# GpSimd multiplies first in each iteration, and ranking moves one iteration later with masked scores

## What was changed

- GpSimd's multiplication of tile i-1 comes first in its iteration, ahead of the powers and scatters; the heads that VectorE takes over are counted by the scatters and puts of the iteration before.
- The variance step of VectorE is done for tile i-5 (before: i-4) and stands behind the multiplication by v. Scores are turned, copied and compared one iteration later (tile i-6; the last two tiles stay at i-5), so that all batches but the last are ranked one iteration later.
- The score row of a tile is written masked: TensorE adds a large negative triangle (identity times mask, bf16) to the turned scores of the tile, and once more turns the scores of the tile before without a mask; ScalarE copies both (256 columns). VectorE's separate instruction that counted ties is gone. The place of the turned scores is now in psKV, so the projection of keys and values of the iteration waits for the copy.
- TensorE adds up one more column of comparisons per tile, forms hidden units first in two iterations of a batch, and behind the projections otherwise. ScalarE's order is redone around this; the output rows of tile i-6 (before i-5) are scaled. The plans of the last three batches change.

```diff
-    RANK = 13
+    def compared_in(T):
+        return T + 6 if T < NT - 2 else T + 5
+    def ranked_in(b):
+        return compared_in(TB * b + TB - 1) + 1
...
         if b == B - 2:
-            usual["scatter"] = slots(tiles, r + 1, 3)
-            usual["load"], usual["apply"], usual["gate"], usual["turn"] = r + 3, r + 3, r + 3, r + 4
-            usual["hidden"] = {r + 4: hidden[0:2], r + 5: hidden[2:3], r + 6: hidden[3:5], r + 7: hidden[5:6],
-                               r + 8: hidden[6:8]}
-            usual["rows"] = slots(rows, r + 9, 1)
+            p["scatter"], p["load"] = {r + 1: tiles[0:3], r + 2: tiles[3:]}, r + 2
+            p["apply"] = p["gate"] = p["turn"] = r + 4
+            p["hidden"] = {r + 5: hidden[0:2], r + 6: hidden[2:3], r + 7: hidden[3:5], r + 8: hidden[5:]}
+            p["rows"] = p["square"] = slots(rows, r + 9, 1)
...
         if b == B - 1:
-            usual["hidden"], usual["gate"], usual["rows"] = {r + 5: hidden}, r + 5, slots(rows, r + 6, 1)
+            p["hidden"], p["gate"] = {r + 6: hidden}, r + 6
+            p["rows"] = p["square"] = slots(rows, r + 7, 1)
...
+    def turn_scores(i):
+        for T in due_compare(i):
+            pe.wait_ge(score_ready, T + 1)
+            pe.wait_ge(lat_copied, min(i, NT - 1) + 1)
+            pe.wait_ge(kv_copied, min(i, NT))
+            wait(pe, row_copied, T)
+            if T % TB:
+                pe.matmul(psKV[:, 384:512], row_sb[:, (T - 1) % YR, SCORE:SCORE + 1].broadcast_to([P, P]),
+                          ident[:], start=True, stop=True, is_transpose=True)
+            pe.matmul(psKV[:, 256:384], row_sb[:, T % YR, SCORE:SCORE + 1].broadcast_to([P, P]), ident[:],
+                      start=True, stop=False, is_transpose=True)
+            pe.matmul(psKV[:, 256:384], ident_b[:], hide_b[:], start=False, stop=True).then_inc(row_made, 1)
...
             for i in range(LASTS):       # tensor
                 units = due("hidden", i)
                 if i < NT:
+                    if hidden_early(i):
+                        form_hidden(units)
+                    project(i)
                     turn(i)
+                turn_scores(i)
                 form_rows(i)
                 attention_out(T)         # tile i-4
+                project_values(i)
+                count_beats(i)
+                if i < NT and not hidden_early(i):
+                    form_hidden(units)
                 sum_values(T)            # tile i-3
...
             for i in range(LASTS):       # gpsimd
+                T = tile(i, 1)
+                    pool.tensor_tensor(products(T, 0, hp), ..., ALU.mult).then_inc(qk_pool, 1)
                 T = tile(i, 5)           # power and score, route, scatters, norms
...
-                T = tile(i, 1)
-                    pool.tensor_tensor(products(T, 0, hp), ..., ALU.mult).then_inc(qk_pool, 1)
                 for b, s in due("put", i):
...
-                    dve.tensor_scalar(beats[:, T % 2, 0:(n + 1) * P], score_row[:, 0:(n + 1) * P], own, ...)
-                    dve.scalar_tensor_tensor(out=rank_junk[:], in0=score_row[:, n * P:(n + 1) * P], scalar=own,
-                                             in1=not_before, op0=ALU.is_equal, op1=ALU.mult,
-                                             accum_out=ties[:, b % 2, n:n + 1]).then_inc(compared, 1)
+                    dve.tensor_scalar(beats[:, T % 2, 0:(n + 1) * P], score_row[:, S - (n + 1) * P:S], own, ...,
+                                      accum_out=above[:, b % 2, n:n + 1]).then_inc(compared, 1)
```

More of the change, by code:

```diff
@@ L46, in plan @@
     def plan(b):
-        r = TB * b + RANK
+        r = ranked_in(b)
         tiles, hidden, rows = list(range(TB)), list(range(FT)), list(range(KS))
-        usual = {"route": r + 1, "scatter": slots(tiles, r + 1, 2), "load": r + 4, "apply": r + 5, "gate": r + 5, "turn": r + 6,
-                 "hidden": slots(hidden, r + 6, 2), "rows": slots(rows, r + 10, 1),
-                 "norm": {r + 13: rows[0:2], r + 15: rows[2:4]}, "put": slots(rows, r + 13, 1)}
+        p = {"route": r + 1, "scatter": slots(tiles, r + 1, 2), "load": r + 4, "apply": r + 5, "gate": r + 5, "turn": r + 6,
+             "hidden": slots(hidden, r + 6, 2), "rows": slots(rows, r + 10, 1), "square": slots(rows, r + 11, 1),
+             "norm": {r + 13: rows[0:2], r + 15: rows[2:4]}, "final": {r + 14: rows[0:2], r + 16: rows[2:4]},
+             "put": {r + 14: rows[0:1], r + 15: rows[1:2], r + 16: rows[2:4]}}
@@ L53, in plan @@
         if b == B - 3:
-            usual["rows"] = {r + 10: [0], r + 11: [1, 2], r + 12: [3]}
-            usual["norm"] = usual["put"] = {r + 13: rows[0:3], r + 14: rows[3:4]}
+            p["rows"], p["square"] = slots(rows, r + 10, 2), slots(rows, r + 11, 2)
+            p["norm"] = p["final"] = {r + 13: rows}
+            p["put"] = {r + 14: rows[0:3], r + 17: rows[3:4]}
         if b == B - 2:
-            usual["scatter"] = slots(tiles, r + 1, 3)
-            usual["load"], usual["apply"], usual["gate"], usual["turn"] = r + 3, r + 3, r + 3, r + 4
@@ L69, in plan @@
-        return usual
+            p["scatter"], p["load"] = {r + 1: tiles[0:3], r + 2: tiles[3:]}, r + 2
+            p["apply"] = p["gate"] = p["turn"] = r + 4
+            p["hidden"] = {r + 5: hidden[0:2], r + 6: hidden[2:3], r + 7: hidden[3:5], r + 8: hidden[5:]}
+            p["rows"] = p["square"] = slots(rows, r + 9, 1)
+            p["norm"] = slots(rows, r + 10, 1)
+            p["final"] = p["put"] = {r + 10: rows[0:1], r + 11: rows[1:2], r + 12: rows[2:3], r + 14: rows[3:4]}
+        if b == B - 1:
+            p["scatter"], p["load"], p["apply"], p["turn"] = {r + 1: tiles}, r + 1, r + 4, r + 4
+            p["hidden"], p["gate"] = {r + 6: hidden}, r + 6
+            p["rows"] = p["square"] = slots(rows, r + 7, 1)
+            p["norm"] = p["final"] = p["put"] = slots(rows, r + 8, 1)
@@ L71, in build_layer @@
+        return p
     plans = [plan(b) for b in range(B)]
@@ L78, in due_batch, with due_compare @@
         return [b for b in range(B) if plans[b][stage] == i]
-    def due_square(i):
-        return [(b, s) for b in range(B) for s in plans[b]["rows"].get(i if b >= B - 2 else i - 1, ())]
     def hidden_early(i):
[L86 to L96, removed]
+        return i < NT and bool(due("hidden", i)) and (i - ranked_in(0)) % TB in (7 % TB, 9 % TB)
+    def due_compare(i):
+        return [T for T in range(NT) if compared_in(T) == i]
     LASTS = max(i for p in plans for i in p["put"]) + 1
@@ L145, in build_layer @@
         order_sb = sb("order_sb", [P, P])
+        after_own = sb("after_own", [P, TB])
+        ident_b = sb("ident_b", [P, P], BF16)
+        hide_b = sb("hide_b", [P, P], BF16)
         minus_half = sb("minus_half", [P, 8])
@@ L293, in _ @@
                     load_xT(T)
-                T = tile(i, 6)
+                T = tile(i, 7)
                 if T is not None:
@@ L322, in project @@
                 wait(pe, q_copied, T)
-                wait(pe, row_copied, T - 6 + 1)
                 if T < 3:
@@ L341, in project_values @@
                 pe.wait_ge(lat_copied, T + 1)
+                wait(pe, row_copied, T - 6 + 1)
                 pe.matmul(psKV[:], latT_sb[:], wup_sb[:], start=True, stop=True).then_inc(kv_made, 1)
@@ L356, in attention_out @@
                 mm.then_inc(attn_made, 1)
-            def turn_score(i):
-                T = tile(i, 5)
-                if T is not None:
+            def turn_scores(i):
+                for T in due_compare(i):
+                    if T == 0:
+                        pe.wait_ge(hiding_ready, 2)
                     pe.wait_ge(score_ready, T + 1)
-                    wait(pe, q_copied, min(i, NT - 1) + 1)
+                    pe.wait_ge(lat_copied, min(i, NT - 1) + 1)
+                    pe.wait_ge(kv_copied, min(i, NT))
                     wait(pe, row_copied, T)
-                    pe.matmul(psQ[:, 384:512], row_sb[:, T % YR, SCORE:SCORE + 1].broadcast_to([P, P]), ident[:],
-                              start=True, stop=True, is_transpose=True).then_inc(row_made, 1)
+                    if T % TB:
[4 more added lines that the diff above has]
+                    pe.matmul(psKV[:, 256:384], ident_b[:], hide_b[:], start=False, stop=True).then_inc(row_made, 1)
             def turn(i):
@@ L425, in sum_values, with count_beats @@
                 mm.then_inc(oT_made, 1)
+            def count_beats(i):
+                for T in due_compare(i - 1):
+                    b, n = divmod(T, TB)
+                    pe.wait_ge(compared, T + 1)
+                    if n == 0:
+                        wait(pe, rank_ready, b)
+                        pe.matmul(psR[:, 0:TB], zeros_b[:], zeros_b[:, 0:TB], start=True, stop=False,
+                                  skip_group_check=True)
+                    for j in range(n + 1):
+                        mm = pe.matmul(psR[:, j:j + 1], beats[:, T % 2, (n - j) * P:(n - j + 1) * P], ones_col[:],
```

(168 more changed lines are left out.)

33 lines of the change are left out of this document (10 added, 23 removed).

## What the kernel has to compute

```
q = x @ Wq + bq;  kv = (x @ Wdown + bdown) @ Wup + bup      # 16 heads x 16, per token
att = softmax(einsum('bthd,btgd->bthg', q, k) / sqrt(16))   # 16 x 16 per token
out = einsum('bthg,btgd->bthd', att, v) @ Wout + bout
x = layernorm(x + out)
scores = x @ w_router;  top_scores, top_idx = top_k(scores, 512)   # per batch
h = gelu(x[top_idx] @ W1 + b1);  processed = h @ W2 + b2           # 256 -> 1024 -> 256
x[top_idx] += sigmoid(top_scores) * processed
x = layernorm(x)
```

## Where the time went without the edit

| what | value |
|---|---|
| time, median of 3 runs | 860.24 us (859.98 to 861.82) |
| the profiled execution: its time, its span | 860.96 us, 859.2 us |
| mean granted TensorE clock | 0.961 |
| busy share: TensorE, VectorE, ScalarE, GpSimd | 88%, 88%, 72%, 81% |
| chain that ended last: TensorE, GpSimd, VectorE, issue, ScalarE | 24%, 18%, 18%, 11%, 10% |

### Profiler output for the unedited kernel

How to read it: one execution, slowest core, us unless ns; L and a number is a source line. 1 busy time by engine, 2 the same in 40 slices (tenths; PEclk the granted TensorE clock), 3 DMA queues, 4 the chain that set the end, 5 groups by cost and what they waited for, 6 DMA issues and landing times.

```text
span 859.2 us, 14805 instructions
## 1 busy us (share of the span) xinstructions
PE 752.2 (88%) x4363; PEld 587.6 (68%) x4363; DVE 754.1 (88%) x863; ACT 619.7 (72%) x2907; POOL 694.3 (81%) x361
## 2 busy tenths in 40 slices
PE   7777877688999999989999899989999899998983
PEld 4566776577667776777677776777677776775652
DVE  8999999899899999899999999999999999894000
ACT  2788776666887699768887688868887788775331
POOL 3678887988688899989989899989989998944513
PEclk9899889887999999999999999999999999999997
DMA  5000000110001111111011101110101111011100
GB/s 174 14 23 28 25 14 26 38 62 14 26 32 38 44 38 38 38 51 44 26 37 38 58 26 40 35 63 32 38 28 35 57 38 34 18 38 50 63 13 24
DMA packets 30328, 33.43 MB, mean 39 GB/s; under 512 B 4850, under 2 KB 27488, under 8 KB 30248
## 3 DMA queue, kind: packets, MB, share of 16 engines
q1 hardware_dynamic: 24874, 23.22, 8.3%
q0 software_dynamic: 4608, 8.48, 2.8%
q10 hardware_dynamic: 766, 0.79, 0.3%
HBM read 15.61 MB, written 21.10 MB: 43 GB/s over the span
## 4 chain that ended last, share of the span: by engine, by line
PE 24%; POOL 18%; DVE 18%; issue 11%; ACT 10%; POOLq 0%; DVEq 0%; ACTq 0%
POOL qk_prod L730 12%; DVE logits L832 10%; PE psF L397 10%; PE psO L420 6%; DVE pv_prod L852 5%; ACT expo L512 4%; POOL chosen_dram L703 2%; PE psQ L335 2%; ACT L512 2%; PE psF L410 2%; ACT hidT L493 1%; POOL out L738 1%; POOL row_sb L681 1%; PE psW L355 1%; DVE psD L843 1%
## 5 line engine op out<-in xcount | busy, mean ns | idle before, releaser
L730 POOL TENSOR_TENSOR qk_prod<-q_sb,kv_sb 128x4096 f32<-128x4096 f32 (+4 forms) x64 | 507.3, 7926 | 20.2 <-ACT kv_sb L539 20.1
L420 PE MATMUL psO<-ident,pv_prod 128*128 128x128 f32 x2048 | 266.9, 290 | 65.4 <-DVE pv_prod L852 65.1
L512 ACT ACTIVATE expo<-logits,neg_max 128x16 f32<-128x16 f32 x1024 | 299.3, 297 | 26.1 <-DVE neg_max L835 25.8
L420 PEld LDWEIGHTS psO<-ident,pv_prod 128*128 128x128 f32 x2048 | 245.5, 150 | 92.3 <-issue 75.6
L852 DVE TENSOR_TENSOR pv_prod<-psD,kv_sb 128x2048 f32<-128x2048 f32 x128 | 287.3, 2285 | 2.2
L832 DVE TENSOR_REDUCE logits<-qk_prod 128x256 f32<-128x4096 f32 x64 | 282.5, 4414 | 7.0 <-issue 6.3
L512 ACT ACTIVATION_READ_ACCUMULATOR expo<-logits,neg_max 128x1 f32 x1024 | 195.2, 191 | 0.0
L397 PE MATMUL psF<-chosenT,w_sb 128*128 128x512 f32 x256 | 116.5, 598 | 2.6 <-ACT hidT L493 1.5
L410 PE MATMUL psF<-w_sb,hidT 128*128 128x256 f32 x512 | 115.4, 379 | 0.0
L410 PEld LDWEIGHTS psF<-w_sb,hidT 128*128 128x128 f32 x512 | 94.8, 190 | 14.8
L681 POOL TENSOR_TENSOR row_sb<-var,minus_half 128x2 f32<-128x2 f32 x64 | 46.2, 722 | 54.4 <-DVE var L909 54.0
(11 more groups left out here) (116 smaller groups left out, 814.5 us busy)
## 6 DMA issues: line engine op xcount, KB each, us to landing
xT_sb<-xT SPq DMA_DIRECT2D x64, 128.0 KB, 2.0
out<-out_sb SPq DMA_DIRECT2D x64, 128.0 KB, 2.0
chosen_x<-chosen_dram SPq DMA_DIRECT2D x32, 130.0 KB, 2.5
w_sb<-W SPq DMA_DIRECT2D x2, 1024.0 KB, 6.3
chosen_dram<-row_sb,route POOLq DMA_INDIRECT x64, 2.3
out<-plus_sb,target POOLq DMA_INDIRECT x32, 2.5
wq_sb<-Wq ACTq DMA_DIRECT2D x1, 257.0 KB, 3.2
wout_sb<-Wout ACTq DMA_DIRECT2D x1, 256.0 KB, 4.8
```

The costliest lines, as they stand in the source:

```text
L420: mm = pe.matmul(psO[:, a * P:(a + 1) * P], pv_prod[:, g * D + a * P:g * D + (a + 1) * P], ident[:], start=(g == 0 and a == 0), stop=(g == ...
L512: e = nc.scalar.activation(expo[:, u, h * H:(h + 1) * H], logits[:, u, h * H:(h + 1) * H], ACT.Exp, bias=neg_max[:, u, h:h + 1], accum_out ...
L730: pool.tensor_tensor(products(T, 0, hp), heads(q_sb[:, T % QR, 0:hp * DH], 0, hp), keys(T, 0, hp), ALU.mult).then_inc(qk_pool, 1)
```

## Expected

The prediction took VectorE to bound the loop, with TensorE co-binding after the change, and TensorE to bound the tail. 860 - 18 (loop) + 4 (tail) = 846 us, 836 to 857 in 8 of 10 cases.

## Timing with the edit

The kernel now needs 1.7% less time.

| | before | after |
|---|---|---|
| time, median of 4 runs | 860.11 us (859.8 to 861.82) | 846.02 us (845.06 to 846.19) |
| span of the profiled execution | 859.2 us | 844.2 us |
| GpSimd's waits for VectorE's variance, whole span | 54.0 us | 39.3 us |
| start of VectorE's sum of products (logits) for the last tile | 761.42 us | 736.71 us |
| from there to the end | 97.8 us | 107.5 us |

The ratio is 0.983, with a 95% interval from 0.9813 to 0.9847: 1.7% less. By the two profiled executions the loop over the tiles became 24.7 us shorter, and the tail gave back 9.7 us.

What follows compares the result with a forecast made beforehand.

Steps and rivals of the forecast that it cites:

- VectorE setting the pace of the loop alone: Loop over tiles: VectorE, busy 96.67 of 100 us, sets the pace; a tile takes about 11.8 us, 0.4 idle.
- The tie count was put at 17 us of VectorE's time: VectorE in the loop: removing the tie count saves 0.27 us per tile, 17 us over 64 tiles.
- GpSimd's detour through power and scatters: GpSimd in the loop: multiplication of 7.64 us no longer behind power and scatters; nothing counted beyond VectorE's idle time.
- VectorE's wait for the squares was to go: VectorE before its variance step: wait for ScalarE's squares, 6.2 us over 34 tiles or 0.2 us each, should go.
- TensorE was to become co-binding: TensorE in the loop: work rises from about 11.05 to 11.3 us a tile, just above VectorE's new 11.15.
- the forecast's 11.15 us for VectorE's new work: VectorE in the loop: its work per tile after the change, 11.15 us, against 11.4 before.
- The tile was to become 0.3 us shorter: Loop period: falls by about 0.3 us instead of the full 0.47, some 18 us over 60 tiles.
- The tail was to grow by 4 us: Tail, bound by TensorE: three later hidden units of the last batch but one add up to 5 us, 4 counted.

## Review

### Why the prediction came near the time, and where it was wrong

The main cause of the gain that the runs show is a pair of steps: GpSimd multiplies q by k before its power (which makes a tile's scale from VectorE's variance), so that the multiplication no longer stands behind an instruction that waits for VectorE, and VectorE takes the variance one iteration later, so that it no longer waits for ScalarE's squares. From 860.9 us, taking the tie count out alone brought 855.1 us (5.8 us less); with all of the change but this pair the kernel took 864.7 us (9.5 us more again); with the pair too it takes 846.0 us (18.7 us less). Take the 24 tiles from tile 28 on, which take 8.0 us less in all. There GpSimd's wait for the variance fell from 7.3 to 1.2 us, and it is 12.1 us without the pair; VectorE's wait for the squares fell from 4.7 us to none listed, and it is 10.9 us without the pair.

How the 18.7 us divide between the two steps is open, as no run has one without the other. That GpSimd's order matters is argued from the code and the timeline: the power needs the variance, which VectorE took at the end of its iteration, and the multiplication for a later tile stood behind the power, so GpSimd could not run ahead in an iteration without scatters to make up for one with them. Multiplying first, it waits only for keys, queries and a free buffer. The rival is that most came from the variance, which no longer holds up VectorE until the squares are there.

Point by point:

- The forecast rested on VectorE setting the pace of the loop alone. This step failed: its 96.67 busy us of 100 were taken as proof. With the tie count out of the kernel before, VectorE was busy 6.3 us less in 24 tiles, and these took 1.15 us less. GpSimd, at 91.05, looked to have room; but in those 24 tiles 16.8 us of the time that it was not busy were its own issue gaps and 7.3 us the wait for the variance. After the change, of 3.8 us of work added to GpSimd in these tiles 3.7 us showed, and of 6.5 us added to VectorE 3.4. GpSimd's own price in the kernel before was not measured. The Trainium skill, in "Perfetto Trace Analysis", section "Identifying the Most-Contended Engine", says to take the engine of highest occupancy first; by that rule it would have been VectorE here, and the measurement differs: 6.3 us less work on VectorE gave 1.15 us. The Trainium skill, in "Perfetto Trace Analysis", section "Optimization Strategy", says to look for what blocks an engine in its gaps; done for GpSimd, that leads to the 1.21 us in front of a power, ended by the variance.
- The tie count was put at 17 us of VectorE's time. It brought 5.8 us when taken out alone, and cost 9.4 us when put back into the kernel after.
- For GpSimd's detour through power and scatters, the forecast counted nothing beyond VectorE's idle time, 0.4 us a tile. That was too little: the pair of which the new order is one half brought 18.7 us with all else in place.
- VectorE's wait for the squares was to go, and it did, from 6.2 us to 0.0 between 300 and 700 us. It was put at 0.2 us a tile; with the tie count alone taken out it lasted longer: 8.4 us in 24 tiles, 0.35 us a tile.
- TensorE was to become co-binding, with 0.24 us more work a tile. That came true in part. TensorE's busy time did not rise in the 24 tiles (268.11 and 267.44 us), though it has more instructions. Two more turns, 0.22 us a tile, cost 5.8 us in all, and in the 24 tiles 2.2 of 5.3 us. In those tiles each of the three engines costs time if it gets more work: GpSimd the whole of it, VectorE half, TensorE two fifths. Over the whole kernel GpSimd's share is half too (5.2 of 10.2 us). (By its own terms the forecast's 11.15 us for VectorE's new work is 11.13, which changes nothing.)
- The tile was to become 0.3 us shorter, 18 us over the loop. 8.0 us over 24 tiles is 0.33 us, near the forecast, but the tie count that was to bring most of it brought little alone. Over the loop it was 24.7 us: tiles 12 to 20 alone gained 6.8 us (97.76 to 90.94 us), at a granted clock of 0.87 and 0.89, and GpSimd's waits for the variance fell there from 12.7 to 4.7 us. Without the pair these eight tiles took 93.8 us, so 4.0 of the 6.8 us came from the rest of the change.
- The tail was to grow by 4 us, for three hidden units of the last batch but one that come later. It grew by 9.7 us, so this term was sized at less than half, and its reason is not borne out: moving the hidden units one iteration sooner changed the time by 1 us, within the intervals. Some 2.4 us were seen at TensorE's lower clock; the rest is open.

So the sum came out at 846 us by luck: a loop gain taken 6.7 us too small and a tail taken 5.7 us too small cancelled.

### What to carry to other kernels

A busy share in the high nineties does not show that an engine sets the pace: where two engines wait for each other in turn, take some work off one of them, or add some, and see whether its idle time or the period takes it up. An engine at 91% whose timeline has no gaps but its issue gaps can be nearly full, and its one remaining wait is the price to look at. When two steps of a change depend on each other, put each back alone where that can be done: here the order and the variance's iteration were put back together, and what each is worth stayed open.

### What the runs showed of the hardware

An instruction's length on GpSimd is not its price: the added scaling of 128x4 is shown with 0.20 us, and the next instruction starts 0.16 us after its start. The Trainium skill, in "Perfetto Trace Analysis", section "GPSIMD Engine Instruction", says that GpSimd's spans do not compose and to go by the spacing of starts; this trace agrees. On the other side, a scatter takes 0.98 to 1.06 us by its span and 1.37 us from its start to that of the next scatter (468.22 to 469.59 us), and the first behind the score's multiplication has a further 0.41 us of idle time ahead of it. GpSimd's multiplication of 128x4096 took 7.79 us in some tiles and 8.85 us in others; what sets this was not looked into.

On TensorE one and the same piece of work, the 32 matmuls that sum a tile over g, took 3.69 us at a granted clock of 1.00 and 4.93 us where the clock had fallen for a part of it (0.89 over 15 us), behind an idle gap of 3.22 us.
